# The MLP's bias and residual row-adds, moved from TensorE products to two GpSimd adds

**Trace summary.** How to read it: one execution, slowest core, us unless ns; L and a number is a source line. 1 busy time by engine, 2 the same in 40 slices (tenths; PEclk the granted TensorE clock), 3 DMA queues, 4 the chain that set the end, 5 groups by cost and what they waited for, 6 DMA issues and landing times. The chain is left out here.

```text
span 4884.1 us, 76499 instructions
## 1 busy us (share of the span) xinstructions
PE 4105.8 (84%) x21374; PEld 2848.5 (58%) x21374; DVE 4258.4 (87%) x6070; ACT 3579.8 (73%) x6521; POOL 3566.1 (73%) x2235
## 2 busy tenths in 40 slices
PE   3788888888888888888888888888888888888878
PEld 2455555555656665656665555666565666656565
DVE  5898999988989898999899899989899888897782
ACT  4777667777776777777787777778777787777754
POOL 4677677766666677777788777778778887688865
PEclk7899999999999999999999999999999999999999
DMA  2122422434344334333333333333344543455654
GB/s 91 46 90 88 113 87 78 115 117 139 117 129 127 102 104 119 95 109 105 100 92 111 113 94 99 109 108 97 102 116 115 138 135 115 131 146 157 181 166 113
DMA packets 348901, 550.96 MB, mean 113 GB/s; under 512 B 39345, under 2 KB 197170, under 8 KB 348354
## 3 DMA queue, kind: packets, MB, share of 16 engines
q1 hardware_dynamic: 279650, 448.40, 30.4%
q0 software_dynamic: 47616, 65.17, 6.6%
q10 hardware_dynamic: 21216, 32.51, 1.8%
HBM read 432.26 MB, written 180.80 MB: 126 GB/s over the span
## 5 line engine op out<-in xcount | busy, mean ns | idle before, releaser
L610 POOL TENSOR_TENSOR dBx<-dtx,Bbc 128x1024 f32<-128x1024 f32 x1024 | 2461.3, 2448 | 525.3 <-DVE hs L1245 507.8
L1245 DVE TENSOR_TENSOR_SCAN hs<-ps,dBx 128x512 f32<-128x512 f32 x2048 | 2399.9, 1207 | 212.9 <-ACT ps L776 122.7
L776 ACT ACTIVATE ps<-dt,A 128x512 f32<-128x512 f32 x2048 | 1393.8, 689 | 435.8 <-DVE hs L1245 388.8
L988 PE MATMUL ps<-ident,hs 128*128 128x128 f32 x8192 | 1271.1, 286 | 466.7 <-DVE acc L1261 345.3
L988 PEld LDWEIGHTS ps<-ident,hs 128*128 128x128 f32 x8192 | 953.7, 145 | 943.6 <-DVE acc L1261 592.5
L1261 DVE SCALAR_TENSOR_TENSOR acc<-ps,C_tok,acc 128x512 f32<-128x512 f32 x1664 | 1181.5, 736 | 161.2 <-PE ps L988 147.4
L645 POOL DMA_INDIRECT X_slots<-xs,slots x248 | 247.7, 999 | 272.5 <-DVE slots L1386 205.3
L669 POOL DMA_INDIRECT fx<-Y_slots,slots x224 | 354.0, 1580 | 70.9 <-issue 41.0
L953 PE MATMUL ps<-xnT,w_in 128*128 128x512 f32 x512 | 273.7, 656 | 81.0 <-DVE xc L1234 80.2
L1234 DVE SCALAR_TENSOR_TENSOR xc<-ps,conv_w,xc 128x511 f32<-128x511 f32 (+2 forms) x384 | 286.0, 745 | 45.3 <-ACT xc L740 31.3
L1152 PE MATMUL ps<-xsT,wx 128*128 128x128 f32 x2432 | 314.3, 278 | 5.2 <-ACT xsT L870 4.2
(11 more groups left out here) (222 smaller groups left out, 6350.8 us busy)
## 6 DMA issues: line engine op xcount, KB each, us to landing
Bbc<-B_scratch SPq DMA_DIRECT2D x512, 256.0 KB
wx<-in_experts SPq DMA_DIRECT2D x304, 384.0 KB
Y_slots<-zeros SPq DMA_DIRECT2D x228, 256.0 KB, 4.6
xin<-X_slots SPq DMA_DIRECT2D x304, 128.5 KB
Y_slots<-xin SPq DMA_DIRECT2D x304, 128.0 KB
xt<-in_x SPq DMA_DIRECT2D x32, 512.0 KB, 4.7
shared<-xt ACTq DMA_DIRECT2D x30, 512.0 KB
fx<-shared SPq DMA_DIRECT2D x28, 512.0 KB, 5.2
```

Source lines behind the costliest of these rows:

```text
L610: pool.tensor_tensor(dBx[u % 3][:], dtx[b % 2][:, 2 * h:2 * h + 2, :], Bbc[g % NBB][:, n % CH:n % CH + 1, :].broadcast_to([P, 2, T]), ALU. ...
L776: act.activation(psA[s % 2][:], dt[b % 2][:, j, :], ACT.Exp, scale=A[:, j, n:n + 1]).then_inc(s_dA, 1)
L988: i = pe.transpose(psH[w % 2][:, j * P:(j + 1) * P], hs[(n * CT + j) % NHB][:, t * P:(t + 1) * P], ident[:])
L1245: dve.tensor_tensor_scan(hs[s % NHB][:], psA[s % 2][:], dBx[s // 2 % 3][:, s % 2, :], 0.0, ALU.mult, ALU.add).then_inc(s_scan, 1)
```

**Starting point.**

| | us |
|---|---|
| median of three runs | 4893.95 |
| lowest and highest | 4886.51, 4903.38 |
| the profiled execution's own time | 4885.84 |
| its span in the trace | 4884.1 |
| TensorE busy | 4105.8 (84%) |
| VectorE busy | 4258.4 (87%) |
| ScalarE busy | 3579.8 (73%) |
| GpSimd busy | 3566.1 (73%) |

**Task.**

```python
h = x + _mamba(_layernorm(x, norm1_g, norm1_b), ...)
m = _layernorm(h, norm2_g, norm2_b)
m = gelu(m @ mlp_w1.T + mlp_b1) @ mlp_w2.T + mlp_b2
return h + m
...
x = _layernorm(x + _L0_attn_ref(x, ...))        # = x + h + m, normed
x = _layernorm(x + _L0_ffn_ref(x, ...))
```

**Patch.** GpSimd gets two steps in `post`: it adds the bias (now held on all 128 partitions) onto x's tile, and then h1 onto the same tile. TensorE's one-row product of the bias and its product of h1 go; the product of x through the identity stays and starts the group. TensorE waits for both adds before the first group. To make room for the bias tile, `rank` is held once and broadcast, some small tiles are shared, `squared` is BF16, and `NKEPT` goes from 16 to 14. All tables of `AT` are drawn anew, with two more places for GpSimd's `post`.

```diff
 AT = {
...
-    "POOL_post": [84.2144, 85.0196, 94.7805, 104.0407, 104.188, 105.179, 105.2564, 108.9624, 109.0313, 109.5786,
-        112.2958, 114.5586],
+    "POOL_post": [84.4818, 85.035, 86.5809, 88.2492, 95.3229, 103.9123, 105.2374, 106.2112, 106.2343, 106.5905,
+        106.7411, 106.7913, 108.0617, 110.0908],
...
-    NKEPT = 16
+    NKEPT = 14
...
+        b2 = sb("b2", [P, D])
...
-        rank = sb("rank", [P, NTB, NE])
+        rank = sb("rank", [P, NE])
...
-        squared = sb("squared", [P, D])
+        squared = sb("squared", [P, D], BF16)
...
-            sp.dma_start(b2, a["mlp_b2"]).then_inc(s_weights, 16)
+            sp.dma_start(b2[:], a["mlp_b2"].broadcast_to([P, D])).then_inc(s_weights, 16)
...
                 for b in range(NB):
                     yield b
                     yield from normed("mid", b, s_var_mid, s_rstd_mid, s_norm_mid, b)
+                    x = xt[b % NX_IN]
+                    yield b
+                    pool.wait_ge(s_out_mm, (b + 1) * 2)
+                    pool.wait_ge(s_weights, ALL_WEIGHTS)
+                    pool.tensor_tensor(x[:], x[:], b2[:].rearrange("p (o d) -> p o d", o=1).broadcast_to([P, NTB, D]),
+                                       ALU.add).then_inc(s_resid, 1)
+                    yield b
+                    pool.wait_ge(s_total["mid"], (b + 1) * NTB)
+                    pool.wait_ge(s_resid, b * 2 + 1)
+                    pool.tensor_tensor(x[:], x[:], h1, ALU.add).then_inc(s_resid, 1)
                     yield b
                     pool.wait_ge(s_mean_post, (b + 1) * NTB)
...
                                 if (t, k) == (0, 0):
                                     pe.wait_ge(s_gelu, (b + 1) * CT)
+                                    pe.wait_ge(s_resid, (b + 1) * 2)
                                 if k == 0:
                                     o = psG[q][:, t * D:(t + 1) * D]
-                                    pe.matmul(o, ident[B2:B2 + 1, B2:B2 + 1].broadcast_to([1, P]), b2, start=True, stop=False)
-                                    pe.matmul(o, ident[:], x[:, 2 * q + t, :], start=False, stop=False)
-                                    pe.matmul(o, ident[:], h1[:, 2 * q + t, :], start=False, stop=False)
+                                    pe.matmul(o, ident[:], x[:, 2 * q + t, :], start=True, stop=False)
```

More of the change, by code:

```diff
@@ L22 @@
 AT = {
[L23 to L40, removed]
[5 rows of a table removed]
-    "ACT_weigh": [8.9569, 9.9125, 10.7999, 10.9268, 35.4955, 35.7791, 35.9923, 39.2852, 66.5383, 66.579, 66.9556,
-        67.0498],
@@ L48 @@
[L48 to L54, removed]
@@ L55 @@
-    "DVE_pre": [-28.5863, -27.7985, -27.2958, -25.513, -24.6503, -24.1816, -22.827, -22.6127, -21.7447, -19.2908,
-        -18.8837, -18.7639],
-    "DVE_scan": [2.8856, 3.3697, 5.1443, 5.3951, 8.3277, 10.1239, 10.6834, 10.9708, 12.3063, 13.9807, 14.0801,
[5 rows of a table removed]
-    "DVE_weigh": [14.8469, 16.3681, 17.3528, 18.6505, 18.886, 19.0624, 20.0085, 20.0085, 20.0085, 20.0085, 22.0307,
[4 rows of a table removed]
-    "PE_experts": [122.8564, 124.066, 126.172, 127.4715, 133.6548, 135.6686, 139.3569, 140.5681, 143.1108, 143.6062,
-        145.4387, 145.6151, 148.7842, 148.9242, 152.293, 152.9181, 157.8096, 158.242, 162.6242, 163.6823, 169.2198,
-        169.3926, 174.8147, 175.662],
@@ L71 @@
[L71 to L75, removed]
[4 rows of a table removed]
-    "PE_pre": [-33.8504, -32.6198, -29.5516, -28.6851, -25.6048, -25.4563, -22.5446, -22.269, -18.6955, -18.6799,
-        -17.0478, -16.5881, -16.3931, -16.0128, -14.7243, -14.1732, -12.4319, -10.711, -9.8115],
@@ L82 @@
-    "PE_results": [124.7703, 129.448, 137.3879, 141.0301, 143.9937, 146.2114, 150.3786, 154.129, 159.5367, 166.0153,
-        171.1978, 185.4746],
-    "PE_turn": [9.0012, 10.7333, 10.8066, 12.6871, 12.8977, 13.7713, 15.8002, 15.9903, 17.7158, 17.7499, 17.9117,
[5 rows of a table removed]
-    "POOL_finish": [142.4813, 143.8018, 145.8918, 147.9589, 149.7381, 149.8828, 149.8912, 150.4062, 152.9036,
-        155.3642, 156.2143, 156.6337, 157.4517, 160.7397, 162.0057, 162.8836, 162.937, 163.6029, 167.8808, 168.7141,
-        182.6585, 184.3464, 186.0575, 188.6853, 189.1587, 195.0384, 195.6057, 197.2903, 204.1521, 205.4386],
@@ L93 @@
-    "POOL_post": [84.2144, 85.0196, 94.7805, 104.0407, 104.188, 105.179, 105.2564, 108.9624, 109.0313, 109.5786,
-        112.2958, 114.5586],
-    "POOL_pre": [-113.8685, -36.7838, -1.4233, 6.2442],
-    "POOL_scan": [4.8698, 11.0045, 13.105, 13.105, 13.4985, 13.6958, 14.1761, 17.3363, 18.621, 20.9889, 24.3334,
-        24.7571, 24.8867, 26.4704, 27.6871, 27.6998, 27.7724, 27.9392, 28.8263, 30.5892, 31.9724, 33.7873, 37.8974,
-        38.9543, 42.7177, 52.023, 52.1201, 53.522, 55.098, 55.4401, 61.1273, 62.5238],
@@ L99 @@
-    "SP_B_rows": [-8.4169],
-    "SP_B_spread": [-4.5568, -3.7517, 1.4447, 9.2536, 14.2377, 16.1456, 21.0567, 22.3631, 27.192, 28.3401, 35.4268,
-        37.4948, 40.3712, 40.4561, 42.2539, 49.0057],
-    "SP_behind": [-60.8412, 224, 410],
-    "SP_clear": [-60.8312, -58.5583, -55.8551, -50.6302, -41.323, -41.323, -38.9959, -24.0274, -23.8632, -22.6523,
-        -14.3152, -11.0408, -1.9789, 74.0528, 77.6396, 80.6374, 83.0428, 84.4844, 105.8878],
-    "SP_experts": [114.1252, 119.7225, 124.8737, 128.876, 132.853, 141.9178, 147.6783, 150.4657, 151.7285, 156.3131,
-        165.1428, 173.414],
@@ L107 @@
-    "SP_finish": [140.1056, 161.3954, 177.9993],
-    "SP_inputs": [-67.787],
-    "SP_last": [22.4349, 24.0079, 24.074, 33.4011, 54.077, 56.4291, 65.501, 66.0845],
-    "SP_results": [99.1891, 129.6493, 140.7183, 147.1314, 148.4751, 150.1894, 151.3634, 162.9371, 163.4691, 169.6185,
-        180.6328, 192.011],
+    "ACT_experts": [125.6426, 125.997, 128.8896, 129.8846, 132.9513, 133.7365, 137.0088, 138.4261, 140.1387, 140.2624,
+        144.6427, 144.9178, 147.1744, 148.5618, 154.0052, 155.032, 157.7453, 160.4544, 161.8369, 162.0316, 167.286,
+        167.922, 173.9464, 183.0692],
@@ new lines @@
+    "ACT_finish": [152.1864, 153.0423, 153.0423, 154.3639, 154.7742, 154.7745, 154.9672, 155.0396, 156.0986, 156.1501,
+        156.8703, 156.9294, 167.7216, 168.6929, 169.1561, 169.5989, 170.1073, 170.2324, 170.3738, 170.8293, 171.6954,
+        172.7004, 173.5996, 174.3829, 193.1835, 194.7, 195.4712, 197.0184, 198.0109, 199.1418, 199.1434, 200.1807,
+        201.1532, 201.1532, 201.1532, 201.5433],
+    "ACT_last": [108.8823, 127.3671, 127.5867, 136.8513, 142.4199, 142.4199, 142.4199, 142.4199],
@@ new lines @@
+    "ACT_post": [57.3592, 62.1397, 62.3188, 65.2918, 69.6053, 77.4449, 77.5772, 81.9481, 81.9481, 81.9481, 82.6305,
+        82.7598, 82.7875, 83.8269, 83.8554, 84.3177, 84.5142, 85.6203, 85.8744, 87.8933, 88.4639, 89.2347, 90.5684,
+        99.3629, 99.4866, 99.6397, 99.6523, 100.3574, 100.6375, 102.4832, 103.4512, 105.7506, 107.015, 114.8343],
+    "ACT_pre": [-65.6504, -64.2682, -63.0795, -62.898, -53.9855, -53.1047, -49.6889, -48.3665, -36.3431, -34.3198,
+        -32.3919, -32.3447, -32.1073, -30.5391, -29.9002, -25.0265, -22.5095, -20.3455, -19.0627, -15.8146, -13.0736,
+        -10.776, -9.3415, -7.0246, -4.996, -2.9401],
@@ new lines @@
+    "ACT_results": [127.5045, 127.6726, 131.2926, 131.7026, 135.9963, 136.0999, 139.4706, 139.673, 142.1637, 143.5069,
+        146.274, 146.9456, 150.878, 151.1723, 156.5847, 157.0445, 160.683, 161.0228, 165.541, 165.9095, 171.1723,
+        171.2825, 188.7932, 188.9559],
+    "ACT_scan": [1.1251, 2.3902, 4.5935, 4.6083, 5.7469, 6.2487, 8.6562, 8.8195, 9.8159, 10.4739, 10.8492, 12.2454,
[5 rows of a table added]
+    "ACT_weigh": [8.7861, 9.771, 10.2691, 10.8227, 35.3249, 35.719, 35.8137, 39.2127, 66.983, 67.2671, 68.0906,
+        68.3664],
@@ new lines @@
+    "DVE_experts": [124.1086, 130.464, 131.9711, 140.597, 144.8276, 146.2388, 149.951, 153.4827, 158.8994, 164.8069,
+        168.7239, 179.0971],
+    "DVE_last": [108.9371, 127.4608, 140.45, 143.5238, 143.9555, 145.957, 146.7691, 146.7783, 146.9613, 147.2254,
+        148.5886, 150.8338, 158.4957, 231.4742, 233.0037, 233.5396],
+    "DVE_meta": [105.666, 107.7562, 109.12, 109.4325],
+    "DVE_post": [71.0331, 71.839, 75.1757, 75.3869, 94.1002, 96.7049, 97.4494, 97.713, 98.6618, 101.6486, 102.1445,
+        102.6385, 103.2609, 103.3317, 103.9636, 103.9672, 104.0959, 104.5423, 104.7768, 107.4206],
@@ new lines @@
+    "DVE_pre": [-28.7012, -27.6932, -27.3475, -25.2494, -24.6793, -24.3011, -23.0517, -23.0277, -22.0551, -20.5452,
+        -19.9764, -18.6882],
+    "DVE_scan": [3.3333, 3.6162, 3.7794, 3.7794, 8.6943, 10.156, 10.156, 10.9907, 12.2606, 13.3618, 15.0859, 16.2192,
[5 rows of a table added]
+    "DVE_weigh": [14.3162, 16.6519, 17.1006, 17.2929, 19.0585, 19.0585, 19.4076, 19.9731, 20.0702, 20.1421, 22.1496,
[4 rows of a table added]
+    "PE_experts": [123.2877, 124.0204, 127.0774, 127.4354, 135.4079, 136.0097, 139.2525, 140.434, 143.0171, 143.2656,
```

(52 more changed lines are left out.)

**Predicted.** VectorE was taken to set the pace, TensorE second. From 4894 us, 29 us won on the wait for transposed products and 4 us given back made 4869 us, range 4815 to 4922.

**Outcome.** The kernel now needs 0.77% more time.

| | before | after |
|---|---|---|
| median, us | 4895.88 (4 runs) | 4933.07 (4 runs) |
| span of the profiled execution, us | 4884.1 | 4932.8 |
| TensorE busy, us | 4105.8 | 4022.1 |
| VectorE busy, us | 4258.4 | 4254.3 |
| VectorE idle (span less busy), us | 625.7 | 678.5 |

The changed kernel takes 1.0077 times the time of before, 95% interval 1.0062 to 1.0092: 37 us more. VectorE does the same work in both; all of the longer time is idle time of VectorE, 53 us more.

A forecast was written before the change was run, and what follows sets the result against it.

The forecast's parts named there:

- the places might shift the time by some tens of us either way: Redrawn order tables of all engines: some tens of us either way, priced by no row.
- 4894 - 29 + 4: Forecast sum: 4894 us, less 29 won on TensorE, plus a few for adds without slack, start-up and tail: 4869 us.
- the 29 us of gain: VectorE's wait for transposed products: TensorE's relief of roughly 3% takes a fifth of 147.4 us.
- the way to a longer time that the forecast had named: Adds ahead of dBx on GpSimd hold scans 2.36 us; half of 64: 4970 us, a fifth: 4924; slower 0.23.
- A fifth of VectorE's wait for the transposed products comes back, 29 us: VectorE waits 147.4 us for TensorE's transposed products; the relief was to win 29 us of it.
- 131 to 166 us of TensorE: One-row and h1 products leaving TensorE, not the first bound: 4.1 to 5.2 us per sequence, over 32 sequences.
- Most of the adds fit into GpSimd's waiting: GpSimd's two adds, 151 us in all, mostly fit its 507.8 us wait for VectorE to free dBx buffers.
- the rival that the forecast named: GpSimd adds ahead of dBx hold scans; at half of 64 adds 76 us lost, 4970 us; slower 0.23.
- VectorE sets the pace: Steady part: VectorE busy 829.6 of 913 us, ahead of TensorE 788.9 and GpSimd 707.5.

**Why the prediction was wrong.**

Forecast was a gain of 25 us or so, 4869 us in a range of 4815 to 4922; the kernel took 4933.07 us, 37 us more than before.

**The main cause is the redrawn places**, the tables that fix the order of work on every engine. With the new tables put into the kernel before, and nothing else changed, it took 4932.03 us against 4896.3 us (ratio 1.0076, 1.0048 to 1.0104), which is the whole of the measured loss (1.0077). On top of these tables the move of the row-adds itself is worth nothing: 4932.03 us without it, 4933.07 us with it. The forecast said that the places might shift the time by some tens of us either way, had no row for it, and put it into the sum as zero. It measured +36 us. By the forecast's own sum, 4894 - 29 + 4 + 36 = 4905 us would still have been inside its range; it left the range because the 29 us of gain, the next step, failed too, and 4894 + 4 + 36 = 4934 us is what was measured. With the changed kernel's new tables but without its adds the time was 4930.22 us, so the loss is not that of adds that hold the scans, the way to a longer time that the forecast had named. What it consists of shows in VectorE's waits with the tables alone changed: 21 us more for ScalarE's exponentials (122.7 to 143.8), 21 us more for the experts' tanh (61.7 to 82.6), 14 us more for the product that ranks the tokens (9.4 to 23.7), a part of it made up by shorter waits elsewhere; VectorE's idle time grew by 45 us. It is spread over the run: in each of the four stretches of 913 us from 457 to 4109 us VectorE was busy 4 to 11 us less. Which of the tables brings it was not tried, since the tables of the engines depend on one another, and why the new order makes these waits longer is not shown; both stay open.

**"A fifth of VectorE's wait for the transposed products comes back, 29 us" failed.** The trace of before has that wait at 147.4 us. With the old places, one product instead of three and no adds at all, TensorE was busy 87 us less, and the wait was 151.2 us and the time 4902.38 against 4895.08 us (ratio 1.0013, 0.9998 to 1.0029). With the new places the relief was worth nothing either: 4932.03 us with three products and no adds, 4930.22 us with one. It was worth something only beside the adds: 12 us in the redrawn order, 25 us in the old one. In the changed kernel that wait did fall, to 121.9 us, close to the forecast's 29 us, but by another way: with the new places and one product it was 146.2 us without the adds and 121.9 us with them, while the wait for dBx, the input that GpSimd makes for the scans, was 33.4 us without and 74.4 us with them. VectorE stood still at one place in place of the other. The two products per group had been priced at 131 to 166 us of TensorE. The busy time fell by 84 us in the changed kernel, and the clock goes with a part of the rest: the mean granted clock went from 0.963 to 0.953 with the relief alone, and the time at the lower of its two levels, 1.2 rather than 2.4 GHz, from 363 to 465 us. The Trainium skill, on its page "TensorE: Matmul & The Clock Gate", section "What's actually happening", says that the default state is the throttled one and that activity releases it. By that rule, a lighter TensorE is granted less, and the fall from 0.963 to 0.953 agrees; the fall to 0.950 with the new places alone came with no less work. The clock does not explain the loss. With all three products back beside the adds, the clock was 0.947 and the time 4944.96 us; with the places alone it was 0.950 under the old, heavier load. Nor do the waits that grew stand where the clock was low. With the places alone the time at 1.2 GHz grew from 363 to 496 us, but of the wait for the exponentials 3.8 us ended there before and 3.9 us after, of the wait for the tanh 12.8 and 13.1 us; only the ranking product's wait has more, 8.9 and 14.8 us. Whether a stretch at the lower level makes waits longer further on, no run separated.

**"Most of the adds fit into GpSimd's waiting" was half right.** Their price was right: 2.36 us each forecast, 2.25 us each in busy time. How they fit depends on what stands beside them. In the old order four of GpSimd's issues of gathers (indirect transfers of expert results) and both adds came in one row, with 13.7 us from one dBx to the next, and VectorE stood still 5.37 us for it; its wait for dBx over the span rose from 40.2 to 130.8 us, and the adds cost 62 us (4902 to 4964), or 94 us with the three products kept (4895 to 4989). Before the gathers begin, at about 1920 us, the adds held up the scans almost nowhere (one wait of 0.7 us after the start-up). In the redrawn order three gathers stand in that row and an add goes between them, it is 11.0 us from one dBx to the next, and VectorE stood still 2.16 us; the wait for dBx rose from 33.4 to 74.4 us, and the adds cost 3 us (4930 to 4933), or 13 us with three products kept (4932 to 4945). So the rival that the forecast named, adds ahead of dBx holding the scans, is real and large in the old order, and the redrawn tables take most of it away, but charge 36 us of their own. The Trainium skill says on "PSUM — Partial Sum Buffer", in "Engine vs sequencer instructions", that GpSimd's queue is strict first in, first out; the timeline agrees, with the dBx products starting only after the second add, at 2403.32 us, while VectorE waited for them.

**That VectorE sets the pace held.** Its busy time is 4258.4 before and 4254.3 after, and all that was lost is its idle time.

**What to carry to other kernels.**

Where several strands are woven into fixed orders, a change of the work and a new order are two changes: price each apart, by running the old work in the new order, before crediting either. A total of idle time on an engine says little about whether new work fits; look at the longest run of work that the engine already does between two products its consumer needs (here 13.7 us with the adds, against three buffers). New work is better put outside of it; that is argued from the two orders, and no run moved the adds alone. Taking work from the second busiest engine brought nothing by itself here, even where the busiest one was seen waiting for it.

**What the runs showed of the hardware that was not expected.**

The granted clock of TensorE moved by one to two hundredths with small changes of load and order (0.963, 0.953, 0.950, 0.943), though TensorE was busy 82 to 84% of the span in these runs. Executions of one kernel differ as well, but the range of the kernel before stands apart from the others: 0.958 to 0.967 for the kernel before, 0.950 to 0.957 with one product and no adds in the old order; with the new places alone it was 0.948 to 0.951. Of the 131 to 166 us of products taken out in the old order, only 87 us left TensorE's busy time. The two adds of 128x1024 together brought 144 us of busy time in 64 adds, 2.25 us each, against 2.36 us for the add that the kernel had. The add of the bias, with one operand broadcast over the four rows of tokens, had records of 2.35 to 2.97 us, the add of h1, with none, 2.17 to 2.78 us; many overlap the gather issue ahead of them, so the runs do not price the broadcast apart.
